# Row maxima of an attention kernel turned in one matmul per head and laid into their row by a DMA

### Which function is being tuned?

```python
b, c, h, w = x.shape                      # 8, 512, 32, 32
x_norm = _group_norm(x, norm_w, norm_b)   # 32 groups
qkv = jnp.einsum('bchw,oc->bohw', x_norm, qkv_w) + qkv_b[None, :, None, None]
q, k, v = ...                             # 8 heads of 64
attn = jnp.einsum('bhdi,bhdj->bhij', q * scale, k)
attn = jax.nn.softmax(attn, axis=-1)
out = jnp.einsum('bhij,bhdj->bhdi', attn, v)
out = jnp.einsum('bchw,oc->bohw', out.reshape(b, c, h, w), proj_w) + proj_b[None, :, None, None]
return x + out
```

### What does the change do?

R is one matmul for a head where it was eight: the 128x8 column block becomes 8x128 in a bank, ScalarE copies it negated into a tile of 8x128, waits for its own write and issues a DMA that lays the eight rows behind each other in partition 64 of `q_lm`. The scores wait for the DMA where they waited for ScalarE. The last maxima of a head move one step up, other maxima are put elsewhere in the steps before, and one normalization of even heads goes from step 5 to step 6.

```diff
-MIX = ["v0 v1 m0 v2 m1 v3 v4 m2 m3 v5 m4 m5 v6 m6 m7 r0 v7 r1",
-       "v2 m0 v3 m1 m2 v4 m3 m4 v5 m5 m6 m7 v6 r0 v7 r1"]
+MIX = ["v0 v1 m0 v2 m1 v3 v4 m2 m3 v5 m4 m5 m6 m7 v6 r0 v7",
+       "v2 m0 v3 m1 m2 v4 m3 m4 v5 m5 m6 m7 v6 r0 v7"]
...
-EVEN_STEPS = ["MM,,,", "MM,,MM,", "D,MM,,", ",,MM,", ",MM,,", ",MM,,MM", ",,,R", ",,R,"]
-ODD_STEPS = [",,,QQ", ",D,KK,", ",,MM,", ",,MM,", "MM,,,MM", ",,MM,R", ",MM,,MM", ",,MM,R"]
+EVEN_STEPS = ["MM,,,", "MM,,MM,", "D,MM,,", ",MM,,MM", ",MM,,", ",MM,,", ",,,R", ",,"]
+ODD_STEPS = [",,,QQ", ",D,KK,", ",,MM,", ",MM,MM,", "MM,,,MM", ",MM,,MM", ",MM,,", ",R,,"]
...
-NORMALIZE_AT = (5, 4)
+NORMALIZE_AT = (6, 4)
...
 # ScalarE
-sc.activation(q_lm[STACK[a]][D:D + 1, half_of(n)], ps[0:1, :], ACT.Copy,
-              scale=-1.0).then_inc(act_drained, 1)
+nth, tiles = layer * HEADS + a, mtile[a % 2]
+if nth >= 2:
+    act.wait_ge(mrow_landed, 16 * (nth - 1))
+sc.activation(tiles[:, :], ps[0:JT, 0:P], ACT.Copy, scale=-1.0).then_inc(act_drained, 1)
+act.wait_ge(act_drained, upto("act", layer, item))
+act.dma_start(q_lm[STACK[a]][D:D + 1, :].bitcast(F32), tiles[:, :].bitcast(F32)).then_inc(mrow_landed, 16)
...
 # VectorE, after the last maximum of a head (before: after each half of them)
-v.reduce_max(mcol[:, tiles], mx[:, tiles, :], axis=AX.X).then_inc(maxima_made, 1)
+v.reduce_max(mcol[:, :], mx[:, :, :], axis=AX.X).then_inc(maxima_made, 1)
...
 # TensorE, R
-pe.wait_ge(maxima_made, HALVES * (layer * HEADS + a) + n + 1)
-for t in range(JT // HALVES):
-    done = mm(out[0:1, t * P:(t + 1) * P], mcol[:, n * 4 + t:n * 4 + t + 1], ident_r[:, :], start=True, stop=True)
-done.then_inc(filled_act, 1)
+pe.wait_ge(maxima_made, layer * HEADS + a + 1)
+mm(out[0:JT, 0:P], mcol[:, :], ident_r[:, :], start=True, stop=True).then_inc(filled_act, 1)
...
 # TensorE, the second scores matmul of a half, first tile of a head
-pe.wait_ge(act_drained, upto("act", layer, ("mrow", h, n)))
+pe.wait_ge(mrow_landed, 16 * (layer * HEADS + h + 1))
```

More of the change, by code:

```diff
@@ L72, in max_pair @@
     return [("max", head, tile * HALVES + n) for n in range(HALVES)]
-MIX = ["v0 v1 m0 v2 m1 v3 v4 m2 m3 v5 m4 m5 v6 m6 m7 r0 v7 r1",
-       "v2 m0 v3 m1 m2 v4 m3 m4 v5 m5 m6 m7 v6 r0 v7 r1"]
+MIX = ["v0 v1 m0 v2 m1 v3 v4 m2 m3 v5 m4 m5 m6 m7 v6 r0 v7",
+       "v2 m0 v3 m1 m2 v4 m3 m4 v5 m5 m6 m7 v6 r0 v7"]
 MIX_BANKS = [(W0, W1), (W0, W1), (W2, S0), (W0, W1), (W2, S0), (S1, S2), (W0, W1), (W2, S0)]
-ACT_START = ["hk0a hk1a hq0a ck0a ck1a cq0a v0 hq1a v1 cq1a v2 hk0b hk1b v3 hq0b hq1b v4 v5 ck0b r0 ck1b cq0b cq1b v6 v7 r1",
-             "hk1a hk0a v0 hq0a ck1a v1 ck0a cq0a hq1a cq1a hq0b hk0b v2 hk1b v3 hq1b ck0b cq0b v4 cq1b ck1b v5 v6 r0 v7 r1"]
+ACT_START = ["hk0a hk1a hq0a ck0a ck1a cq0a v0 hq1a v1 cq1a v2 hk0b hk1b v3 hq0b hq1b v4 v5 ck0b ck1b cq0b cq1b v6 r0 v7",
+             "hk1a hk0a v0 hq0a ck1a v1 ck0a cq0a hq1a cq1a hq0b hk0b v2 hk1b v3 hq1b ck0b cq0b v4 cq1b ck1b v5 v6 r0 v7"]
 DVE_START = ["lk0a lk1a m0 lq1a lq0a m1 lk0b lq0b lk1b m2 m3 lq1b m4 m5 m6 m7",
@@ L124, in dve_start @@
     return start_order(DVE_START[layer])
-EVEN_STEPS = ["MM,,,", "MM,,MM,", "D,MM,,", ",,MM,", ",MM,,", ",MM,,MM", ",,,R", ",,R,"]
-ODD_STEPS = [",,,QQ", ",D,KK,", ",,MM,", ",,MM,", "MM,,,MM", ",,MM,R", ",MM,,MM", ",,MM,R"]
+EVEN_STEPS = ["MM,,,", "MM,,MM,", "D,MM,,", ",MM,,MM", ",MM,,", ",MM,,", ",,,R", ",,,"]
+ODD_STEPS = [",,,QQ", ",D,KK,", ",,MM,", ",MM,MM,", "MM,,,MM", ",MM,,MM", ",MM,,", ",R,,"]
 LAST_STEPS = [",,,", ",,,", ",,,", ",,,", ",D,,", ",,,", ",,,", ",,,"]
@@ L140, in head_slots @@
         queues = {"Q": [("q", pair, n) for n in range(HALVES)], "K": [("k", pair, n) for n in range(HALVES)],
-                  "M": [i for t in range(JT) for i in max_pair(nxt, t)], "R": [("mrow", nxt, n) for n in range(HALVES)]}
+                  "M": [i for t in range(JT) for i in max_pair(nxt, t)], "R": [("mrow", nxt, 0)]}
         heads.append([])
@@ L316, in build @@
         mcol = sb("mcol", [P, JT], F32R)
+        mtile = [sb(f"mtile{i}", [JT, P], F32R) for i in range(2)]
         stats = sb("stats", [P, KT, HALVES, 6])
@@ L349, in build @@
         hi_copied = sem("hi_copied")
+        mrow_landed = sem("mrow_landed")
         w_hi_made = sem("w_hi_made")
@@ L756, in maximum @@
                 v.reduce_max(mx[:, t, n:n + 1], ps[:, :], axis=AX.X).then_inc(dve_drained, 1)
-                if i % JT == JT - 1:
+                if i == HALVES * JT - 1:
                     dve.wait_ge(dve_drained, upto("dve", layer, item))
-                    half, tiles = i // JT, slice(i // JT * JT // 2, (i // JT + 1) * JT // 2)
                     before = (layer, h - 1) if h > 0 else (layer - 1, LAST)
                     if before[0] >= 0:
-                        dve.wait_ge(filled_act, upto("filled_act", before[0], ("mrow", before[1], half)))
-                    v.reduce_max(mcol[:, tiles], mx[:, tiles, :], axis=AX.X).then_inc(maxima_made, 1)
+                        dve.wait_ge(filled_act, upto("filled_act", before[0], ("mrow", before[1], 0)))
+                    v.reduce_max(mcol[:, :], mx[:, :, :], axis=AX.X).then_inc(maxima_made, 1)
             def half_stats(layer, kt, n):
```

### What does the profiler show before the change?

How to read it: one execution, slowest core, us unless ns; L and a number is a source line. 1 busy time by engine, 2 the same in 40 slices (tenths; PEclk the granted TensorE clock), 3 DMA queues, 4 the chain that set the end, 5 groups by cost and what they waited for, 6 DMA issues and landing times.

```text
span 537.0 us, 6566 instructions; the slowest of 8 cores (533.2 to 537.0 us)
## 1 busy us (share of the span) xinstructions
PE 527.5 (98%) x2325; PEld 329.2 (61%) x2325; DVE 368.3 (69%) x566; ACT 300.4 (56%) x519; POOL 257.9 (48%) x144
## 2 busy tenths in 40 slices
PE   6999999999999999999999899999999999999997
PEld 4478666556655666545788675755565566555466
DVE  4677727776777578858772864487678767874873
ACT  2563759456845775472155746765586558546410
POOL 3620390956197629480061009375908790957000
PEclk9899999999999999999999999999999999999999
DMA  8120010100010100021010001020001000000004
GB/s 225 51 80 0 2 39 11 49 1 20 16 45 5 54 21 0 11 89 41 0 40 0 1 0 39 1 62 0 21 0 60 0 21 2 19 0 21 0 1 156
DMA packets 8960, 16.18 MB, mean 30 GB/s; under 512 B 2144, under 2 KB 5216, under 8 KB 8928
## 3 DMA queue, kind: packets, MB, share of 16 engines
q1 hardware_dynamic: 8784, 15.50, 9.3%
q10 hardware_dynamic: 144, 0.26, 0.1%
HBM read 10.51 MB, written 2.10 MB: 23 GB/s over the span
## 4 chain that ended last, share of the span: by engine, by line
PE 95%; DVE 1%; DMA 1%; ACT 1%; issue 0%; POOL 0%; SPq 0%; POOLq 0%
PE bank L983 30%; PE bank L1170 22%; PE bank L1155 13%; PE bank L1052 12%; PE bank L1160 11%; PE bank L1014 3%; PE bank L1058 2%; DMA x_res<-x 1%; PE bank L1070 1%; DVE q_lm L748 0%; PE bank L1078 0%; PE bank L1064 0%; DVE stats L772 0%; ACT q_hh L623 0%; ACT k_h L623 0%; ACT k_lh L633 0%
## 5 line engine op out<-in xcount | busy, mean ns | idle before, releaser
L756 DVE TENSOR_REDUCE mx<-bank 128x1 f32<-128x512 f32 x256 | 163.7, 683 | 59.3 <-PE bank L1052 55.6
L692 ACT ACTIVATE probs<-bank 128x512 f32<-128x512 f32 x256 | 143.4, 598 | 88.3 <-PE bank L1160 81.9
L565 POOL TENSOR_TENSOR sum_pool<-sum_pool,probs 128x1024 f32<-128x1024 f32 x68 | 162.7, 2393 | 7.3 <-ACT probs L692 2.5
L1170 PE MATMUL bank<-probs,v_sb 128*64 128x512 f32 x512 | 124.4, 605 | 0.0
L565 POOL TENSOR_TENSOR sum_pool<-sum_dve,probs 128x1024 f32<-128x1024 f32 x14 | 33.2, 2371 | 178.7 <-ACT probs L692 165.6
L1155 PE MATMUL bank<-q_hh,k_lh 128*128 128x512 f32 x256 | 107.2, 419 | 0.0
L1160 PE MATMUL bank<-q_lm,k_h 65*128 65x512 f32 x256 | 101.6, 397 | 0.0
L1052 PE MATMUL bank<-k_lh,q_hh 128*128 128x512 f32 x256 | 82.4, 406 | 1.9 <-ACT q_hh L631 1.5
L1155 PEld LDWEIGHTS bank<-q_hh,k_lh 128*128 128x128 f32 x256 | 48.3, 189 | 40.7 <-issue 18.7
L1170 PEld LDWEIGHTS bank<-probs,v_sb 128*64 128x64 f32 x512 | 30.9, 136 | 57.7 <-issue 30.2
L1052 PEld LDWEIGHTS bank<-k_lh,q_hh 128*128 128x128 f32 x256 | 46.7, 190 | 25.0 <-DVE mx L756 11.4
(11 more groups left out here) (79 smaller groups left out, 594.9 us busy)
## 6 DMA issues: line engine op xcount, KB each, us to landing
w_stage<-weights SPq DMA_DIRECT2D x15, 512.0 KB, 3.5
recips<-dens SPq DMA_DIRECT2D x96, 32.0 KB, 1.8
y<-x_res SPq DMA_DIRECT2D x8, 256.0 KB, 2.2
x_res<-x SPq DMA_DIRECT2D x3, 512.0 KB, 10.4
sum_pool<-weights SPq DMA_DIRECT2D x1, 512.0 KB, 11.9
x_res<-x ACTq DMA_DIRECT2D x1, 256.0 KB, 5.0
x_res<-x SPq DMA_DIRECT2D x1, 256.0 KB, 4.8
par<-params SPq DMA_DIRECT2D x1, 28.0 KB, 7.0
```

The costliest lines, as they stand in the source:

```text
L565: gp.tensor_tensor(sum_pool[:, :], (sum_dve if first else sum_pool)[:, :], probs_of(layer, h, tile)[:, :], ALU.add).then_inc(adds_pool, 1)
L692: sc.activation(probs_of(layer, h, j)[:, half_of(n)], bank[SCORE_BANKS[g % 3]][:, :], ACT.Exp, scale=SCALE).then_inc(exps_done, 1)
L756: v.reduce_max(mx[:, t, n:n + 1], ps[:, :], axis=AX.X).then_inc(dve_drained, 1)
L1170: done = mm(o_ps[h % 2][rows_of(half), :], v_sb[:, j, h * D:(h + 1) * D], probs_of(layer, h, j)[:, half_of(half)], start=(j == 0), stop=(j ...
```

### What were the times without the change?

| what | before |
|---|---|
| median of 3 runs | 537.46 us (537.25 to 537.74) |
| the profiled execution | 538.69 us |
| span of its slowest core | 537.0 us (the eight: 533.2 to 537.0) |
| TensorE busy | 527.5 us, 98% |
| VectorE busy | 368.3 us, 69% |
| ScalarE busy | 300.4 us, 56% |
| GpSimd busy | 257.9 us, 48% |
| TensorE's share of the chain that ended last | 95% |
| of it, the matmuls of L1058 (R) | 2% |

### What was expected?

TensorE, 98% busy, was taken to bound the kernel. The sum was 537.5 - 6.7 + 6.6 + 3.6 + 0.8 = 541.8 us, stated as 541 us for partly overlapping waits, range 534.5 to 546.5.

### What happened to the run time?

New time over old: 1.0123, so slower.

The changed kernel takes 544.74 us (median of 4 runs, 544.35 to 545.69) against 537.6 us before on the same chip: a ratio of 1.0123, 95% interval 1.0086 to 1.0161, so 7 us slower. It lies in the stated range (534.5 to 546.5), 3.7 us above the 541 us given. (In the diff above, the entry for step 7 of even heads reads `",,,"` in the kernel: four empty slots.)

What follows compares the result with a forecast made beforehand.

Steps and rivals of the forecast that it cites:

- The saving in matmuls: TensorE at R: 32 groups of four matmuls go, sixteen single matmuls of about 0.06 us remain, saving 6.7 us.
- Odd heads: TensorE at R waits for VectorE's sixteen reductions and normalization: 1.1 us in each of six odd heads, 6.6 us.
- Even heads: Step 5's second matmul finds its bank undrained behind two reciprocals: 0.6 us in each of six heads, 3.6 us.
- The DMA: Row lands about 3.1 us after R in even heads: 0.1 us in eight heads, 0.8 us; odd heads in time.
- The deduction of 0.8 us: Taken off the whole sum, 541.8 us to 541 us, because waits partly overlap.
- The rival: VectorE's order leaves TensorE nearly no wait, one delay being counted twice; saving stays, 532 us; chance of faster 0.26.

### Why was the prediction right in direction, and where it was off?

The forecast was slower, 541 us in a range of 534.5 to 546.5; the kernel went from 537.6 to 544.7 us. The main cause is that TensorE waits on VectorE: with every reduction halved the changed kernel takes 530.7 us, 14.1 us less, while the kernel before gains only 1.8 us from the same edit. The two leave a saving of 5.1 us (535.7 to 530.7) and 12.3 us of new waits. The new places of the maxima alone, with the old eight matmuls and no DMA, took 550.8 us.

- **The saving in matmuls, put at 6.7 us.** Measured 5.1 us with VectorE eased. The term was too large by 1.6 us, and the odd heads hold that: with halved reductions an even head got 0.44 us shorter by the change, about the 0.42 us of the forecast, an odd head only 0.13 us. There R still started 0.15 us late, and the two groups it replaced had cost 0.19 us each and not 0.24, since they stood right behind the value matmuls, where the next matmuls lose 0.1 us without them and 0.05 us with them.
- **Odd heads, put at a wait of 1.1 us each from one sum: sixteen reductions, the normalization and the last reduction, done in one go, end after TensorE reaches R.** This step failed as reasoning, and its size for R, 0.8 us before an allowance for idle time, was near by luck. It took 0.675 us for a reduction from a row of four with idle time in it; back to back they take 0.61 us (six in 3.68 us), and by the same sum, in the times of the trace before, VectorE would end at 468.1, ahead of TensorE at 468.4. (The kernel did show the idle time that the forecast allowed for: 1.1 us behind the values of step 3.) R is 0.82 us late for another reason. The last four reductions cannot start before TensorE has done the values of step 5 and the pair behind them: this pair's first result (0.5 us), four reductions (2.5 us), the last one (0.17 us) and the step from there to R (0.14 us) have to fit into the 2.55 us that TensorE needs from that pair to R. With the normalization moved out of the way the kernel took 545.4 us, nothing gained: VectorE stood idle for 1.56 us in its place. The sum also missed the banks: with two pairs in step 3 and VectorE behind, matmuls wait for undrained banks, 0.6 us in a typical odd head, where 0.1 us was lost before. So an odd head waits 1.4 us, and not 1.1.
- **Even heads, put at 0.6 us each because a reciprocal keeps a bank undrained.** The mechanism is right and the size nearly: 0.5 us at the named matmul and 0.1 us behind it, and 0.12 us at a pair before. With the reciprocals cut to 8 of 128 columns, 0.6 us per such head went, on all cores. The slowest core gained nothing by it (544.7 us), since on four cores the maxima's DMA now was issued 0.04 us behind weight loads of 512 KB and the scores waited 1.4 to 3.3 us for it.
- **The DMA, put at 0.8 us in all.** Too much: no core waited for it. The scores that need the row began 2.3 us after the issue in even heads and 2.8 us in odd ones, where 1.9 us were enough. Without that work between it is dear: with R put back behind the maxima's old places the kernel took 553.9 us, with 13.9 us of waits for the DMA on the slowest core and a lower clock besides.
- **The starts of the two layers, put at nothing.** R also waited there for its last reduction, 0.8 us in the first layer and 0.4 us in the second.
- **The deduction of 0.8 us, from 541.8 to 541, as waits partly overlap.** No run shows an overlap of this kind.
- **The rival, that bank waits and the wait at R are one delay counted twice.** In an odd head they add up. The bank waits come before step 5's values or in the pair behind them, and odd heads with 0.6 and with 0.9 us of them have the same 0.82 us at R.

The sum of the forecast, 541.8 us, was 2.9 us short: 1.6 us in the saving and 1.3 us in the new waits (12.3 us for 11.0). Of the 14.1 us that the halved reductions gave back, the lengths of the heads on the eight cores hold 12: six odd heads got 1.3 us shorter (33.3 to 32.0; the 0.15 us at R stayed) and six even heads 0.7 us (20.3 to 19.6). The rest lies in the main in the starts of the layers.

The Trainium skill, "DMA: Bandwidth & Descriptors", section "Rules for kernel authors", advises to issue a DMA early and to wait on its semaphore late, so that its fixed cost overlaps. The traces agree: with 2.3 us or more of work between the issue and the scores the DMA cost no wait, and with R put back behind the maxima's old places it cost 1.5 us or more at the end of each odd head.

### What carries over to other kernels?

A producer that feeds TensorE must be looked at in bursts, not in sums: count what it has to do between the last matmul that feeds it and the next that needs it (here four reductions of 0.62 us in 2.55 us of TensorE work). When work is moved up to hide a latency, price the place it leaves and the one it comes to: hiding 1.9 us of DMA here cost 12.3 us of waits against 5.1 us saved, though leaving it open cost more still (553.9 us). A small DMA on the critical path also needs a look at what large load may be issued right before it.

### What did the runs show of the hardware?

With R put back behind the maxima's old places, waits of TensorE of 1.5 us were followed by a fall of its clock in some heads and on some cores: granted 0.80 over the 8.5 us after the wait that ended at 161.52 us, with matmuls 0.43 us apart for a while, which is the 1.2 GHz level; after other waits of the same length (the one that ended at 487.58 us) it stayed at 2.4 GHz. What decides between the two is not shown. The Trainium skill, "TensorE: Matmul & The Clock Gate", section "What's actually happening", gives the same two levels, the lower for an idle engine and the higher for a busy one. The trace shows both levels, and the lower one behind a wait; but it does not come after every wait, and it lasted while TensorE was busy again (8.48 of 8.5 us).

With the short reciprocals, a DMA of 4 KB that ScalarE issued 0.04 us after SyncE issued loads of 512 KB was waited for until 5.8 us after its issue, against 1.9 us with no load near; on the cores where it was issued 0.06 or 0.07 us ahead of the loads, the scores that began 2.3 us after its issue did not wait. The Trainium skill, "DMA: Bandwidth & Descriptors", section "Issuing engines are not separate DMA queues", says that DMAs from different engines run on the same 16 DMA engines and interleave; this trace agrees, as far as such loads held up the small DMA.

A matmul with 8 weight columns of `mcol` held TensorE no longer than 0.06 us, the mean of one of the four single-column matmuls in a group before (0.24 us for four).
